# One scores item for two units of every turn, six slots of transposed queries and keys, and a new order of work on four engines

**Trace summary.** How to read it: one execution, slowest core, us unless ns; L and a number is a source line. 1 busy time by engine, 2 the same in 40 slices (tenths; PEclk the granted TensorE clock), 3 DMA queues, 4 the chain that set the end, 5 groups by cost and what they waited for, 6 DMA issues and landing times.

```text
span 567.9 us, 13463 instructions; the slowest of 8 cores (558.2 to 567.9 us)
## 1 busy us (share of the span) xinstructions
PE 533.4 (94%) x4059; PEld 422.3 (74%) x4059; DVE 453.2 (80%) x1405; ACT 452.0 (80%) x1469; POOL 405.4 (71%) x492
## 2 busy tenths in 40 slices
PE   8999498889999999999999999999999999999875
PEld 4678387677777878778777787787877878778764
DVE  2565264799989889898898998989989899898832
ACT  2554367579899898998989989989799897998943
POOL 2402363569998959989599896998968989678510
PEclk9999799799999999999999999999999999999998
DMA  8738613003013100131000310003000030000000
GB/s 218 175 71 160 124 39 49 2 1 112 21 38 95 38 2 20 35 98 38 2 20 19 113 38 2 21 20 113 21 20 21 20 113 1 2 2 1 2 10 9
DMA packets 39954, 27.05 MB, mean 48 GB/s; under 512 B 10362, under 2 KB 36428, under 8 KB 39884
## 3 DMA queue, kind: packets, MB, share of 16 engines
q1 hardware_dynamic: 38892, 24.94, 17.0%
q0 software_dynamic: 368, 0.54, 0.6%
q10 hardware_dynamic: 624, 0.72, 0.4%
HBM read 23.30 MB, written 2.88 MB: 46 GB/s over the span
## 4 chain that ended last, share of the span: by engine, by line
PE 51%; ACT 20%; DVE 3%; issue 2%; ACTq 0%; DVEq 0%
PE bank L310 8%; ACT p L1298 7%; PE bank L1132 7%; PE bank_pair L1109 6%; PE bank L1144 6%; PE bank L1119 6%; PE bank L1096 5%; PE bank L311 5%; PE bank L312 5%; ACT qkT L1293 3%; PE bank L1202 3%; ACT L1266 3%; DVE uf L1455 2%; ACT gel L1335 2%; ACT sq L1279 1%
## 5 line engine op out<-in xcount | busy, mean ns | idle before, releaser
L1298 ACT ACTIVATE p<-p,mx 128x128 f32<-128x128 f32 x384 | 149.6, 392 | 5.9 <-DVE mx L1408 5.6
L1546 POOL TENSOR_TENSOR rot<-own_crossed 128x512 f32<-128x512 f32 x96 | 123.1, 1283 | 9.4 <-DVE own_crossed L1424 9.3
L1530 POOL TENSOR_TENSOR p<-p,ri 128x512 f32<-128x512 f32 x96 | 99.5, 1041 | 36.0 <-DVE ri L1430 34.7
L1424 DVE TENSOR_TENSOR own_crossed<-bank,rot_tab 128x1024 f32<-128x1024 f32 x96 | 116.3, 1212 | 1.4 <-ACT sq L1279 0.7
L1408 DVE CUSTOM_DVE_ANT_0 p<-bank_pair,band_f,rn 128x128 f32<-128x128 f32 x384 | 111.0, 345 | 5.8 <-PE bank_pair L1109 5.8
L1436 DVE COPY pTl<-bank 128x512 f32<-128x512 f32 x96 | 65.4, 681 | 15.5 <-PE bank L1119 15.3
L1298 ACT ACTIVATION_READ_ACCUMULATOR p<-p,mx 128x1 f32 x384 | 72.6, 189 | 0.0
L1109 PE MATMUL bank_pair<-qkT 64*128 64x128 f32 x768 | 68.7, 296 | 4.0 <-DVE mx L1408 1.8
L1109 PEld LDWEIGHTS bank_pair<-qkT 64*128 64x128 f32 x768 | 51.0, 186 | 24.8 <-issue 20.2
L1416 DVE TENSOR_REDUCE ss<-sq 128x8 f32<-128x512 f32 x96 | 63.6, 674 | 0.6 <-ACT sq L1279 0.3
L1552 POOL TENSOR_TENSOR rot<-rot,rn 128x256 f32<-128x256 f32 x96 | 58.4, 614 | 6.1 <-ACT rn L1287 0.9
(11 more groups left out here) (234 smaller groups left out, 1140.3 us busy)
## 6 DMA issues: line engine op xcount, KB each, us to landing
wqkv_raw<-in_L_ffn_Wqkv SPq DMA_DIRECT2D x36, 256.0 KB, 2.7
wo<-in_L_ffn_Wo SPq DMA_DIRECT2D x6, 512.0 KB, 5.2
pos_scratch<-pos_sb SPq DMA_DIRECT2D x32, 80.0 KB, 4.1
sc<-pos_scratch SPq DMA_DIRECT2D x8, 256.0 KB, 6.6
w_raw<-in_L_ffn_W SPq DMA_DIRECT2D x6, 341.0 KB, 3.4
w<-in_L_ffn_W SPq DMA_DIRECT2D x6, 128.0 KB
wk_raw<-in_L_attn_w_ks SPq DMA_DIRECT2D x2, 256.0 KB, 8.8
wv_raw<-in_L_attn_w_vs SPq DMA_DIRECT2D x1, 512.0 KB, 10.1
```

The lines of the kernel that those rows point to most:

```text
L1298: last = nc.scalar.activation(p[:, n % 5, h, :], p[:, n % 5, h, :], ACT.Exp, bias=mx[:, n % 5, h:h + 1], scale=-1.0, accum_out=psums[:, n ...
L1424: nc.vector.tensor_tensor(own_crossed[:, n % 4, :, :, :].rearrange("p c (a h) n -> p c a h n", a=2), banks[n % 2][:, :].rearrange("p (a h ...
L1530: nc.gpsimd.tensor_tensor(p[:, n % 5, :, :], p[:, n % 5, :, :], ri[:, n % 5, :].unsqueeze(2).to_broadcast([128, G, T]), ALU.mult).then_inc ...
L1546: nc.gpsimd.tensor_tensor(halves(rot[:, n % 4, :, :]), halves(own_crossed[:, n % 4, 0, :, :]), halves(own_crossed[:, n % 4, 1, :, :])[:, : ...
```

**Old kernel.**

| | before |
|---|---|
| median of 3 runs | 569.22 us |
| lowest run | 568.24 us |
| the profiled execution's own time | 569.73 us |
| span of its slowest core (core 1) | 567.9 us |
| spans of the 8 cores | 558.2 to 567.9 us |
| PE busy | 533.4 us, 94% |
| DVE busy | 453.2 us, 80% |
| ACT busy | 452.0 us, 80% |
| POOL busy | 405.4 us, 71% |
| PE share of the chain that ended last | 51% |
| ACT share of it | 20% |

**Task.**

```python
def attn_layer(x, Wqkv, qs, ksc, Wo):            # HEADS = 16, DIM_HEAD = 64, DIM = 128
    b, n, _ = x.shape
    qkv = x @ Wqkv
    q, k, v = jnp.split(qkv, 3, -1)
    sh = lambda t: t.reshape(b, n, HEADS, DIM_HEAD).transpose(0, 2, 1, 3)
    q, k, v = (sh(q), sh(k), sh(v))
    q = l2norm(q) * qs
    k = l2norm(k) * ksc
    freqs, scale = rotary_tables(n)
    cos, sin = (jnp.cos(freqs), jnp.sin(freqs))
    q = q * cos * scale + rotate_half(q) * sin * scale
    inv = 1.0 / scale
    k = k * cos * inv + rotate_half(k) * sin * inv
    out = local_attention(q, k, v)               # scores * 8, window mask, softmax, times v
    out = out.transpose(0, 2, 1, 3).reshape(b, n, INNER)
    return out @ Wo

def ffn_layer(x, g, bln, W1, b1, W2, b2):
    mu = x.mean(-1, keepdims=True)
    var = ((x - mu) ** 2).mean(-1, keepdims=True)
    xn = (x - mu) / jnp.sqrt(var + 1e-05) * g + bln
    hg = xn @ W1 + b1
    a, gate = jnp.split(hg, 2, -1)
    return a * jax.nn.gelu(gate, approximate=False) @ W2 + b2

for i in range(DEPTH):                            # DEPTH = 6
    x = attn_layer(shift_tokens(x), Wqkv[i], q_scale[i], k_scale[i], Wo[i]) + x
    x = ffn_layer(shift_tokens(x), ln_g[i], ln_b[i], W1[i], b1[i], W2[i], b2[i]) + x
```

**Change tried.** The scores of units 6 and 7 of a turn become one item: eight heads' products one after the other, unit 6 in the first half of the two banks and unit 7 in the second, with one wait ahead and one semaphore increment of 2 behind. Other odd units write and read the second half too. `qkT` has six slots instead of four, and `keep_qk` waits for the scores of six units earlier. The orders of TensorE, ScalarE, VectorE and GpSimd are written anew: in the turns, in the opening and at the end. In TensorE's turn, scores of units 6 and 7 stood beside the attention products of pairs 1 and 2 before; afterwards the joint item stands between `project_qk` and `project_v`. One of the opening's short clock-holding matmuls is placed ahead of the context values, and those of the end are spread out. The lists of ScalarE, VectorE and GpSimd, which are long, are left out below, and so is most of TensorE's opening.

```diff
--- before.py
+++ after.py
@@ -939,7 +939,8 @@
         NORMS = 8
         rn = sb("rn", [128, NORMS, 2, 2 * G])
         rot = sb("rot", [128, 4, 2 * G, DL])
-        qkT = sb("qkT", [128, 4, 4, T])
+        QK_KEPT = 6
+        qkT = sb("qkT", [128, QK_KEPT, 4, T])
@@ -989,6 +990,8 @@
 
         TURNS = FFNS
         UNIT, TWO_UNITS, BATCH = [(count // TURNS, count, 1) for count in (ALL_UNITS, UNIT_PAIRS, BATCHES)]
+        SCORE_GROUPS = ((0,), (1,), (2,), (3,), (4,), (5,), (6, 7))
+        SCORES = (len(SCORE_GROUPS), len(SCORE_GROUPS) * TURNS, 1)
         FFN, EARLIER_FFN, LAYER, LATER_LAYER = (1, FFNS, 1), (1, FFNS - PAIRS, 1), (1, LAYERS, PAIRS), (1, LAYERS - 1, PAIRS)
 
         def in_turn(order, begun, ended):
@@ -1096,18 +1099,22 @@
                     last = nc.tensor.transpose(qkT_ps[:, c * T:(c + 1) * T], rot[:, n % 4, 2 * c:2 * c + 2, :].rearrange("p h n -> p (h n)"), ident[:, :])
                 last.then_inc(L["T1"], 1)
 
-            def scores(n):
-                pe.wait_ge(L["qkT"], n + 1)
-                if n >= 1:
-                    pe.wait_ge(L["mx"], n)
+            def scores(k):
+                turn, group = divmod(k, len(SCORE_GROUPS))
+                units = [turn * (ALL_UNITS // TURNS) + u for u in SCORE_GROUPS[group]]
+                pe.wait_ge(L["qkT"], units[-1] + 1)
+                if k >= 1:
+                    pe.wait_ge(L["mx"], units[0])
                 else:
                     pe.wait_ge(S1["pT"], 2 * B)
                     pe.wait_ge(S1["x1"], B)
-                for h in range(G):
-                    rows = slice(h % 2 * DL, h % 2 * DL + DL)
-                    c = h // 2
-                    last = nc.tensor.matmul(s_ps[:, h % 2, c * T:(c + 1) * T], qkT[rows, n % 4, h // 2, :], qkT[rows, n % 4, 2 + h // 2, :], start=True, stop=True)
-                last.then_inc(L["S"], 1)
+                for n in units:
+                    kept = qkT[:, n % QK_KEPT]
+                    for h in range(G):
+                        rows = slice(h % 2 * DL, h % 2 * DL + DL)
+                        c = n % 2 * 2 + h // 2
+                        last = nc.tensor.matmul(s_ps[:, h % 2, c * T:(c + 1) * T], kept[rows, h // 2, :], kept[rows, 2 + h // 2, :], start=True, stop=True)
+                last.then_inc(L["S"], len(units))
 
...
-                (scores0, 6), (scores0, 7), (hold_clock, 0), (turn_tokens2, 0), (turn_probs0, 3), (queries2, 0), (attend0, 2), (scores2, 0),
-                (attend0, 3), (turn_probs0, 4), (turn_probs0, 5), (hold_clock, 1), (hold_clock, 2), (attend0, 4), (turn_tokens2, 1),
-                (turn_probs2, 0), (queries2, 1), (turn_probs0, 6), (attend0, 5), (scores2, 1), (attend2, 0), (turn_probs0, 7), (hold_clock, 3),
-                (attend0, 6), (turn_tokens2, 2), (attend0, 7), (hold_clock, 4), (turn_update, 0), (project2, 0), (turn_probs2, 1), (queries2, 2),
-                (scores2, 2), (turn_normed, 0), (hold_clock, 5), (attend2, 1), (project_qk, 0), (project_qk, 1), (turn_update, 1), (project2, 1),
...
+                (values0, 0), (hold_clock, 0), (values0, 1), (values0, 2), (turn_probs0, 0), (values0, 3), (scores0, 2), (scores0, 3),
...
+                (attend0, 1), (turn_probs0, 2), (scores0, 7), (attend0, 2), (turn_tokens2, 0), (hold_clock, 1), (queries2, 0), (turn_probs0, 3),
...
+                (attend0, 5), (scores2, 1), (turn_probs0, 6), (attend2, 0), (turn_probs0, 7), (hold_clock, 2), (attend0, 6), (hold_clock, 3),
+                (attend0, 7), (hold_clock, 4), (turn_update, 0), (turn_tokens2, 2), (turn_probs2, 1), (project2, 0), (queries2, 2),
+                (hold_clock, 5), (scores2, 2), (turn_normed, 0), (attend2, 1), (project_qk, 0), (project_qk, 1), (turn_update, 1), (project_qk, 2),
...
             in_order(first)
             last = [
-                (turn_probs, 90), (turn_qk, 93), (second_product, 10), (scores, 93), (project_v, 46), (turn_qk, 94), (turn_probs, 91),
-                (scores, 94), (turn_qk, 95), (turn_out, 0), (turn_probs, 92), (scores, 95), (attend, 45), (turn_probs, 93), (project_v, 47),
-                (turn_probs, 94), (attend, 46), (turn_probs, 95), (attend, 47), (project_out_first, 11), (project_out_last, 11), (centre, 11),
-                (variance, 11), (hold_clock_late, 0), (hold_clock_late, 1), (hold_clock_late, 2), (gates, 11), (last_chunk, 11), (turn_out, 1),
+                (turn_probs, 90), (turn_qk, 93), (second_product, 10), (scores, 82), (project_v, 46), (turn_qk, 94), (turn_probs, 91),
+                (turn_qk, 95), (scores, 83), (turn_probs, 92), (turn_out, 0), (attend, 45), (hold_clock_late, 0), (turn_probs, 93),
+                (project_v, 47), (turn_probs, 94), (attend, 46), (turn_probs, 95), (attend, 47), (project_out_first, 11), (project_out_last, 11),
+                (hold_clock_late, 1), (centre, 11), (variance, 11), (gates, 11), (hold_clock_late, 2), (last_chunk, 11), (turn_out, 1),
                 (hold_clock_late, 3), (values, 11), (second_product, 11),
             ]
             in_turn([
-                (project_v, TWO_UNITS, 1, 2), (project_qk, UNIT, 7, 2), (turn_probs, UNIT, 1, 2), (gates, FFN, 0, 3), (scores, UNIT, 4, 2),
-                (last_chunk, FFN, 0, 3), (attend, TWO_UNITS, 0, 2), (values, FFN, 0, 3), (turn_probs, UNIT, 2, 2), (turn_qk, UNIT, 5, 2),
-                (second_product, FFN, 0, 3), (project_v, TWO_UNITS, 2, 2), (scores, UNIT, 5, 2), (turn_probs, UNIT, 3, 2), (turn_qk, UNIT, 6, 2),
-                (project_qk, UNIT, 0, 1), (project_qk, UNIT, 1, 1), (attend, TWO_UNITS, 1, 2), (scores, UNIT, 6, 2), (turn_qk, UNIT, 7, 2),
-                (turn_probs, UNIT, 4, 2), (project_qk, UNIT, 2, 1), (project_v, TWO_UNITS, 3, 2), (project_qk, UNIT, 3, 1),
-                (turn_probs, UNIT, 5, 2), (turn_qk, UNIT, 0, 1), (scores, UNIT, 7, 2), (attend, TWO_UNITS, 2, 2), (project_qk, UNIT, 4, 1),
-                (project_v, TWO_UNITS, 0, 1), (turn_probs, UNIT, 6, 2), (scores, UNIT, 0, 1), (project_out_first, FFN, 0, 2),
-                (turn_probs, UNIT, 7, 2), (project_qk, UNIT, 5, 1), (turn_qk, UNIT, 1, 1), (attend, TWO_UNITS, 3, 2), (scores, UNIT, 1, 1),
-                (turn_qk, UNIT, 2, 1), (project_out_last, FFN, 0, 2), (turn_qk, UNIT, 3, 1), (project_qk, UNIT, 6, 1), (centre, FFN, 0, 2),
-                (scores, UNIT, 2, 1), (variance, FFN, 0, 2), (turn_probs, UNIT, 0, 1), (turn_qk, UNIT, 4, 1), (scores, UNIT, 3, 1),
+                (scores, SCORES, 3, 2), (turn_probs, UNIT, 1, 2), (gates, FFN, 0, 3), (scores, SCORES, 4, 2), (last_chunk, FFN, 0, 3),
+                (attend, TWO_UNITS, 0, 2), (values, FFN, 0, 3), (turn_qk, UNIT, 5, 2), (turn_probs, UNIT, 2, 2), (second_product, FFN, 0, 3),
+                (project_v, TWO_UNITS, 2, 2), (scores, SCORES, 5, 2), (turn_probs, UNIT, 3, 2), (turn_qk, UNIT, 6, 2), (project_qk, UNIT, 0, 1),
+                (project_qk, UNIT, 1, 1), (attend, TWO_UNITS, 1, 2), (turn_qk, UNIT, 7, 2), (turn_probs, UNIT, 4, 2), (project_qk, UNIT, 2, 1),
+                (scores, SCORES, 6, 2), (project_v, TWO_UNITS, 3, 2), (turn_probs, UNIT, 5, 2), (turn_qk, UNIT, 0, 1), (project_qk, UNIT, 3, 1),
+                (attend, TWO_UNITS, 2, 2), (project_qk, UNIT, 4, 1), (scores, SCORES, 0, 1), (project_v, TWO_UNITS, 0, 1),
+                (turn_probs, UNIT, 6, 2), (project_out_first, FFN, 0, 2), (turn_probs, UNIT, 7, 2), (project_qk, UNIT, 5, 1),
+                (turn_qk, UNIT, 1, 1), (attend, TWO_UNITS, 3, 2), (scores, SCORES, 1, 1), (turn_qk, UNIT, 2, 1), (project_out_last, FFN, 0, 2),
+                (project_qk, UNIT, 6, 1), (turn_qk, UNIT, 3, 1), (centre, FFN, 0, 2), (scores, SCORES, 2, 1), (variance, FFN, 0, 2),
+                (turn_probs, UNIT, 0, 1), (project_v, TWO_UNITS, 1, 1), (project_qk, UNIT, 7, 1), (turn_qk, UNIT, 4, 1),
             ], first, last)
             in_order(last)
 
@@ -1288,9 +1295,9 @@
 
             def keep_qk(n):
                 act.wait_ge(L["T1"], n + 1)
-                if n >= 4:
-                    act.wait_ge(L["S"], n - 3)
-                nc.scalar.activation(qkT[:, n % 4, :, :].rearrange("p c n -> p (c n)"), qkT_ps[:, :], ACT.Copy).then_inc(L["qkT"], 1)
+                if n >= QK_KEPT:
+                    act.wait_ge(L["S"], n - QK_KEPT + 1)
+                nc.scalar.activation(qkT[:, n % QK_KEPT, :, :].rearrange("p c n -> p (c n)"), qkT_ps[:, :], ACT.Copy).then_inc(L["qkT"], 1)
...
```

More of the change, by code:

```diff
@@ L1223, in stream_tensor @@
             first = [
[L1224 to L1227, removed]
@@ L1236, in stream_tensor @@
[L1236 to L1239, removed]
+                (warm_up, 0), (relative, 0), (turn_biases, 0), (turn_inputs, 0), (relative, 1), (keys, 0), (queries, 0), (keys, 1), (queries, 1),
@@ new lines, in stream_tensor @@
+                (queries, 2), (positions, 0), (relative, 2), (relative, 3), (positions, 1), (queries, 3), (positions, 2), (keys, 2), (queries, 4),
```

(65 more changed lines are left out.)

80 lines of the change are left out of this document (19 added, 61 removed).

**Predicted.** TensorE was taken to bound the twelve turns. From 569.2 us, 2 us of net TensorE work, 2 us of waits and 0.5 us of opening were subtracted, giving 564.7 us, range 556 to 573.

**Outcome.** About level: a run takes 0.40% more time than it did.

The changed kernel is slightly slower. Against the kernel before on the same chip its time has the ratio 1.0040 (95% interval 1.0023 to 1.0057); the medians are 571.47 us (21 runs) and 568.31 us (21 runs). The forecast was 564.7 us. The medians take in the slow runs, in which cores of one die show a lower granted clock, and the ratio leaves these out, so it is the ratio that is to be read: 0.4%, or about 2.3 us.

What follows compares the result with a forecast made beforehand.

Steps and rivals of the forecast that it cites:

- 4.0 us of gain forecast: In the twelve turns: net 2 us from less TensorE work and 2 us from fewer of its short waits.
- the gain forecast for the opening: Ahead of the turns: the new opening order shifts the clock loss by chance, counted as 0.5 us of gain.
- TensorE bounds the turns: In the twelve turns: TensorE is busy 48.82 us of a 50 us window, VectorE and ScalarE some 45 us each.
- The term: In each turn: scores of two units cost 1.02 us instead of 1.30, saving 0.28 us, 3.4 us over twelve turns.
- The entry cost of an item that stands alone: In each turn: one more entry into scores from a full-array item costs about 0.1 us, 1.3 us in all.
- the waits: Over the turns: TensorE idles about 9 us; six slots and new orders may take a quarter of it, 2 us.
- The strongest way to the other side: In each turn: unit 6's delayed row maximum and late ScalarE work add 0.7 us of wait, ending at 574 us.

**Why the prediction was wrong.**

The prediction was 564.7 us, a gain of 4.5 us. Measured was a ratio of 1.0040 (1.0023 to 1.0057), a loss of about 2.3 us. Each kernel was cut at the start of the variance matmul, which stands once in each of the twelve turns: ten whole turns, the last turn from the eleventh of these marks to the twelfth, and the close from there to the end. The main cause of the loss is the end of the kernel, which the prediction did not count. The new end orders make the last turn 33.15 us long instead of 31.41, and the close 14.74 us instead of 14.38; the turns gained only 0.9 us in all. With the end orders of the kernel before put back, the last two units' scores as two items among them, and nothing else, the last turn was 31.41 us again and the ratio 0.9983 (0.9963 to 1.0003).

Of the 6.8 us between the forecast and the measured change, 3.1 us lie in the turns (4.0 us of gain forecast, 0.9 us measured) and 2.1 us in the last turn and the close (nothing forecast). 0.5 us are the gain forecast for the opening, and 1.1 us are not accounted for.

- That TensorE bounds the turns, and that scores of two units in one item, the joint item, save work on it, was right. The term was too large: 0.28 us a turn were forecast from the attention product's 1.02 us, measured were 1.09 us for the joint item, so 0.20 us less than two single items.
- The entry cost of an item that stands alone was sized well: 0.10 us forecast, 0.10 us measured (a step of 0.33 us instead of 0.23 us). TensorE's busy time fell by 0.31 us a turn, more than the 0.10 us that the two measured terms leave; where the other 0.2 us went was not traced.
- The step that failed in the turns is that of the waits. Six slots and new orders were to take a quarter of TensorE's idle time away, 2 us in all. Instead it rose from 0.60 to 0.83 us a turn. The rise stands at the transposition of the probabilities: TensorE idled 1.6 us ahead of it in a stretch of 280 us, against 0.0 us before, half of it for VectorE's copy. Ahead of the scores, where the six slots were to help, it idled 1.5 us against 1.4 us. The turn gained 0.09 us where work and waits together were forecast to give 0.33 us. The six slots were not run by themselves.
- The sum had no term for the last turn and the close. There, no following turn's work fills the gaps. At full clock 0.8 us of the last turn's 1.7 us came from ScalarE's order, with the exponentials of one unit put behind a copy that itself waits for TensorE; 0.1 us came from the joint item at the end. The remaining 0.8 us went away when the end orders of VectorE and TensorE were put back too. Those two were not split further: in the trace two transpositions stand behind a wait that they filled before, and a clock-holding matmul of 0.53 us, moved there from the close, stands among the last units' work. Moving one attention product forward gave 0.04 us.
- The strongest way to the other side was a new wait of 0.7 us in each turn at the row maximum of unit 6. In the changed kernel a third of that came, and at another place, the 0.2 us at the transposition of the probabilities. A wait three times the forecast one comes with either part alone: 39.67 us a turn with the joint item in the old orders, where TensorE waited 2.13 us a turn for a copy that stood behind the row maximum of unit 6, and 38.69 us with the new orders and two items, where it waited 2.32 us for that row maximum. So the new orders of the turns are not a second gain beside the joint item; in the orders tried, each needs the other.
- The opening was taken as 0.5 us of gain by chance, from clocks of 0.982 and 0.996 that are means over whole cores, not over the part ahead of the turns. In the first pair of traces it was 1.5 us longer, with the cores at the lower clock for 14 us instead of 8.5 us before the first mark. This looked like a cause, and did not repeat: with the old opening lists put back the first mark came at 158.2 us, not earlier than the 157.5 us of the new ones. Over all kernels that were run, the cores' mean first mark lay between 155.7 and 158.0 us with the new lists and between 156.0 and 162.1 us with the old ones, so one execution of each cannot tell them apart.

Open: turns, last turn and close account for 1.2 us of the about 2.3 us that the ratio gives. The other 1.1 us may be the scatter of the opening, but no run pins it down.

**What to carry to other kernels.**

When a pipeline's work lists are written anew, price the first and the last round by themselves: in the last round no later work fills the gaps, and an order that gains in the middle can lose there. Here 1.7 us of one last turn outweighed 0.9 us from ten others. An item made longer to save its start also holds its first half's consumers until its second half is made. In the old orders VectorE waited 2.88 us for the joint item, and TensorE 2.13 us behind it. So look first at what stands behind that consumer in each engine's list.

**What the hardware showed besides.**

A wait of 2.1 us on TensorE cost more than itself. With the joint item in the old orders a turn grew by 3.6 us. On one core six of its ten turns were 1.0 to 1.2 us longer than the other four: behind the wait the granted clock had fallen to its lower level (1.2 GHz), and the projection's matmuls of 512 columns stepped by 0.43 us instead of 0.23 us. With the last two units' scores as two items and ScalarE's old end order, gaps of 0.8 and 1.0 us on TensorE in the last turn were the same on all cores, yet the clock fell in or behind the second on three cores of eight only, for 1.5 us more on these three.
